# Attention over 77 keys: q's projection put ahead of the previous tile's second half of values, VectorE's normalisation behind the second shift

## The edit

TensorE's step has `project_q` ahead of `values(t - 1, 1)`. On VectorE `sum_inverse(t - 1)` and `normalise(t - 1)` move from behind the first half's shift to behind the second half's, `weight_low` moves from behind `p_low(t, 0)` to in front of `q_low`, and `q_low` comes ahead of the second half's maximum. On ScalarE `q_high` comes ahead of `weight_abs`. No operation is added or removed, and the last step keeps its order.

```diff
@@ ScalarE, step @@
                     exp(t, 0)
                     if past(t, 2):
                         o_high(t - 2, slot(1 - a, OT_JOB))
+                    q_high(t + 1, 1 - a, slot(a, Q_JOB))
                     weight_abs(t + 1)
-                    q_high(t + 1, 1 - a, slot(a, Q_JOB))
                     p_high(t, 0)
@@ VectorE, step @@
                 p_low(t - 1, 1)
                 softmax_max(t, 0)
                 softmax_shift(t, 0)
-                sum_inverse(t - 1)
-                normalise(t - 1)
                 if ahead(t, 2):
                     x_row_low(t + 2, a)
                 if past(t, 2):
                     o_low(t - 2, slot(1 - a, OT_JOB))
+                weight_low(t)
+                q_low(t + 1, 1 - a, slot(a, Q_JOB))
                 softmax_max(t, 1)
-                q_low(t + 1, 1 - a, slot(a, Q_JOB))
                 softmax_shift(t, 1)
+                sum_inverse(t - 1)
+                normalise(t - 1)
                 p_low(t, 0)
-                weight_low(t)
                 weight_amax(t + 2, a, j + 1)
@@ TensorE, step @@
                 score(t, a, 0, b)
-                if is_tile(t, 1):
-                    pe.wait_ge(vals_lo, 4)
-                values(t - 1, 1, b_before)
                 pe.wait_ge(x_turned, 16 * t)
                 if past(t, 3):
                     pe.wait_ge(gated_done, t - 2)
                 project_q(slot(a, Q_JOB))
+                if is_tile(t, 1):
+                    pe.wait_ge(vals_lo, 4)
+                values(t - 1, 1, b_before)
                 score(t, a, 1, b)
```

## What the kernel has to compute

```python
x = x + tanh(g_xattn) * xattn(layernorm(x), ctx, mask, Wq, Wk, Wv, Wo)
x = x + tanh(g_ffn) * ffn(layernorm(x), w_gate, w_up, w_down)

def xattn(H, T, mask, Wq, Wk, Wv, Wo):       # H (2, 2048, 512), T (2, 77, 512), 16 heads of 32
    q = shape(H @ Wq) * 32 ** -0.5
    k = shape(T @ Wk)
    v = shape(T @ Wv)
    scores = einsum('bhqd,bhkd->bhqk', q, k) + (1 - mask) * finfo.min
    attn = softmax(scores)
    return einsum('bhqk,bhkd->bhqd', attn, v) @ Wo

def fp4_quant_dequant(x):                    # blocks of 16 along the last dimension
    scale = max(max(abs(xb)) / 6, 1e-12)
    return GRID[searchsorted(MID, abs(xb / scale))] * sign(xb) * scale

def fp4_linear(x, w):
    return fp4_quant_dequant(x) @ fp4_quant_dequant(w).T

def ffn(x, w_gate, w_up, w_down):            # inner size 1408
    return fp4_linear(silu(fp4_linear(x, w_gate)) * fp4_linear(x, w_up), w_down)
```

## Baseline

| what | value |
|---|---|
| median of 3 runs | 1078.3 us (1078.04 to 1078.62) |
| the profiled execution | 1077.89 us, its span 1076.1 us |
| whole span: PE, DVE, ACT, POOL busy | 94%, 85%, 50%, 43% |
| 100 to 150 us (attention): PE, DVE, ACT, POOL busy | 45.84, 48.26, 42.88, 41.53 of 50 us |
| the same stretch: granted TensorE clock | 1.00 |

### One profiled run, no edit

The page is one execution under the profiler, slowest core; times in us unless marked ns, Lnnn a source line. Parts: engine busy times, 40 slices in busy tenths (PEclk is TensorE's granted clock), DMA queues, the critical chain, the costliest instruction groups (busy, mean ns, idle before and its releaser), DMA issues.

```text
span 1076.1 us, 19421 instructions
## 1 busy us (share of the span) xinstructions
PE 1008.0 (94%) x6372; PEld 535.9 (50%) x6372; DVE 909.7 (85%) x1544; ACT 533.2 (50%) x947; POOL 465.2 (43%) x659
## 2 busy tenths in 40 slices
PE   3878999999999797999999999999999999999998
PEld 3655555555555443444444444444444444444444
DVE  6889999999999768878888888888788878887867
ACT  4768888888888443333433343334333433343221
POOL 3668888878888433222222232233223222322120
PEclk9889999999999998999999999999999999999999
DMA  7766777777774211322232223222322232223213
GB/s 237 127 119 152 170 157 161 156 150 168 152 167 101 46 20 37 70 59 58 46 73 56 56 46 73 65 47 46 73 66 46 47 72 66 46 54 66 66 37 84
DMA packets 278867, 95.22 MB, mean 88 GB/s; under 512 B 262555, under 2 KB 265243, under 8 KB 278837
## 3 DMA queue, kind: packets, MB, share of 16 engines
q1 hardware_dynamic: 277925, 94.59, 41.1%
q10 hardware_dynamic: 912, 0.25, 0.1%
HBM read 21.71 MB, written 8.39 MB: 28 GB/s over the span
## 4 chain that ended last, share of the span: by engine, by line
PE 61%; DVE 1%; ACT 1%; POOL 1%; issue 0%; DMA 0%; SPq 0%; ACTq 0%; DVEq 0%; POOLq 0%
PE down_ps L1684 21%; PE up_ps L1661 20%; PE gate_ps L1661 20%; PE late_ps L1701 1%; DMA hTl<-h_l 0%; DVE h_neg L1500 0%; ACT squares L1346 0%; ACT z L1352 0%; DVE z_x L1456 0%; DVE h_x L1494 0%; POOL f_rstd L1293 0%; SPq L1247 0%; ACT h_h L1381 0%; ACT row L1342 0%; DVE z_amax L1442 0%
## 5 line engine op out<-in xcount | busy, mean ns | idle before, releaser
L1306 POOL TENSOR_TENSOR h_q<-h_neg,h_nscale 128x768 f32<-128x768 f32 (+1 forms) x62 | 99.8, 1610 | 323.4 <-DVE h_neg L1500 323.4
L1661 PE MATMUL gate_ps<-Fh,zTh 128*128 128x512 f16 (+1 forms) x384 | 139.4, 363 | 3.4 <-ACT silu L1369 2.3
L1369 ACT ACTIVATE silu<-gate_ps 128x512 f32<-128x512 f32 (+1 forms) x96 | 53.5, 557 | 178.5 <-PE gate_ps L1661 178.4
L1661 PE MATMUL up_ps<-Fh,zTh 128*128 128x512 f16 (+1 forms) x384 | 139.4, 363 | 2.1 <-DVE h L1477 2.1
L1661 PE MATMUL up_ps<-Fh,zTl 128*128 128x512 f16 (+1 forms) x384 | 139.4, 363 | 0.0
L1661 PE MATMUL gate_ps<-Fl,zTh 128*128 128x512 f16 (+1 forms) x384 | 139.4, 363 | 0.0
L1661 PE MATMUL gate_ps<-Fh,zTl 128*128 128x512 f16 (+1 forms) x384 | 139.4, 363 | 0.0
L1661 PE MATMUL up_ps<-Fl,zTh 128*128 128x512 f16 (+1 forms) x384 | 139.4, 363 | 0.0
L1477 DVE SCALAR_TENSOR_TENSOR h<-up_ps,silu 128x512 f32<-128x512 f32 (+1 forms) x96 | 62.1, 647 | 87.7 <-PE up_ps L1661 86.7
L1684 PE MATMUL down_ps<-Fh,hTh 128*128 128x512 f16 x341 | 130.0, 381 | 4.1 <-DMA hTl<-h_l 4.1
L1684 PE MATMUL down_ps<-Fl,hTh 128*128 128x512 f16 x341 | 130.0, 381 | 0.0
(11 more groups left out here) (222 smaller groups left out, 2484.6 us busy)
## 6 DMA issues: line engine op xcount, KB each, us to landing
w_raw<-in_units SPq DMA_DIRECT2D x33, 256.0 KB, 2.7
X<-in_x SPq DMA_DIRECT2D x32, 256.0 KB, 3.1
out_x<-X SPq DMA_DIRECT2D x32, 256.0 KB, 2.3
X<-in_Wk SPq DMA_DIRECT2D x2, 512.0 KB, 8.0
X<-in_Wq SPq DMA_DIRECT2D x2, 512.0 KB, 9.6
X<-in_Wv SPq DMA_DIRECT2D x1, 1024.0 KB, 10.6
X<-in_Wo SPq DMA_DIRECT2D x1, 1024.0 KB, 11.1
queries<-q_row SPq DMA_TRANSPOSE x64, 3.3
```

The costliest lines, as they stand in the source:

```text
L1306: nc.gpsimd.tensor_tensor(blocks(h_q[:, halves[i]]), blocks(h_neg[:, halves[i]]), block_scalars(h_nscale[:, half_blocks[i]], half_blocks[i ...
L1369: nc.scalar.activation(silu[:, i, 0:width(c)], gate_ps[i][:, 0:width(c)], ACT.Silu, scale=1 / (X_SCALE * W_SCALE)).then_inc(S["silu"], 1)
L1661: last = nc.tensor.matmul(dst[:, 0:width(c)].rearrange("p (u n) -> p u n", n=P), x[:, a, at], w[:, units + first:units + first + count, k, :],
```

## Timing with the edit

Run time went up by 2.2%.

The changed kernel takes 1100.99 us (median of 4 runs, 1100.51 to 1102.54), the one before 1078.41 us (median of 4 runs, 1078.04 to 1078.62): 22.6 us more, ratio 1.0216 with a 95% interval of 1.0198 to 1.0234. The profiled execution took 1100.51 us, its span 1098.7 us.

The account below looks back on a forecast made before the run. A 9.98 us dependence cycle through TensorE's transpose, ScalarE and VectorE was taken to bound the attention loop; 1.62 us added, less about 0.2 and 0.3, gave about 1.1 us over some 29 steps, 32 us: 1110 us, range 1096 to 1118.

Parts of the forecast that it names:

- The cycle over `prob_ps`: Attention loop, second-half transpose to the next through ScalarE and VectorE: 9.98 us per tile before, 11.1 us after the change.
- the three operations: Reciprocal, normalisation and weight_low, put between o_low and the first half's p_low on VectorE: 0.25 + 0.69 + 0.68 = 1.62 us.
- VectorE's part: From o_low down VectorE's list to the first half's p_low, which frees prob_ps for the next transpose: about 3.9 us before.
- 1.62 less 0.3: On VectorE from o_low to p_low: 1.62 us of added work, less about 0.3 us for overlap of neighbours.
- the idle time in front of `o_low`: VectorE would idle before o_low, with only x_row_low left to cover ScalarE's exp and o_high; no size given.
- ScalarE's part: From the second-half transpose through ScalarE's list to o_high: about 6.1 us; about 0.2 us less as o_low starts when o_high ends.
- 29 x 1.1 = 32: Attention loop: some 29 steps each pay about 1.1 us, 32 us in all; the feed-forward is untouched.
- outside the cycle: TensorE doing q's projection in its wait ahead of the old values was claimed not to touch the loop's 9.98 us cycle.
- The way to the other side: ScalarE's leg shortens as much as VectorE's grows; loop falls to VectorE's 9.65 us a tile, 1069 us; faster had chance 0.07.
- The rival of GpSimd's residual add: Raised after the result: GpSimd's add holding up x_row_low sets the loop; cutting it returns 0.8 to 1.0 us per tile.

## Afterwards

### Why the prediction was right

The forecast was 1110 us, in a range of 1096 to 1118, and slower with a chance of 0.89; measured were 1101.0 us, from 1078.4.

**The main cause.** The change takes the reciprocal and the normalisation, 0.88 us of VectorE's time, out of the one place where VectorE has to wait in any case, and puts them on the chain that ends in the second half's transpose, where every microsecond counts. Behind the first half's shift ScalarE does `exp` and `o_high` before VectorE's `o_low` can start, and `q_high` before `q_low` can; in TensorE's old order the scores for the second maximum come no sooner either. Before, the normalisation filled that time. After, `x_row_low` alone is left to fill it. With two kernels that differ in this place alone (both with `weight_low` and `q_low` ahead of the second maximum and TensorE's old order), the time went from 1088.4 to 1114.2 us when the normalisation moved: 25.8 us, and from 10.40 to 11.24 us per tile. Moved by itself in the kernel before, it cost 48.6 us (1127.1 us): 0.88 us per tile for the lost cover, and 0.87 us because `weight_low` then ran into an operation of GpSimd and took 1.55 us in place of 0.68.

**The balance of the parts**, in the order in which they were added: `weight_low`, `q_low` and `q_high` moved, +10.0 us (1088.4); the normalisation moved as well, +25.8 us (1114.2); TensorE's order changed as well, -13.2 us (1101.0). The sum is 22.6 us, the measured difference. The parts hold for this order alone: the same move of the normalisation cost 25.8 us here and 48.6 us by itself.

**The cycle over `prob_ps`: there, but not alone.** The prediction said that second-half transpose, ScalarE's list to `o_high`, VectorE's list from `o_low` to `p_low` of the first half, and the next transpose form a cycle of 9.98 us, and that the three operations put into its last part make it 11.1 us. The changed kernel's trace shows it: VectorE's part went from 3.87 to 5.19 us, the 1.32 us that the forecast had for it (1.62 less 0.3), TensorE stands 1.68 us for `p_low` at these transposes, and the cycle is 10.86 us in that stretch. In this kernel it is the cycle that sets the pace: ScalarE's `exp` starts 0.49 us after VectorE's first shift has ended, held by ScalarE's own list alone. So the number was no luck. But with all three operations put behind `p_low`, out of this cycle, the kernel still took 1097.4 us (10.78 us per tile, 10.91 in the change). A second round is almost as long: VectorE's own list with the wait for ScalarE in it. In the kernel with the three operations behind `p_low`, `exp` waits 0.83 us for the first shift, and it is 2.99 us from that shift to `q_low`, with 1.37 us of VectorE's work to fill them. The prediction named the idle time in front of `o_low` only as a consequence; it is a limit in its own right. For that reason clearing the one cycle gives back only 3.6 us of the 22.6, and 1088.4 us was reached only with the normalisation back in the hole (and TensorE's old order).

**The size: 1.1 us per tile forecast, 0.88 measured.** The step that was off is what ScalarE's part gives back. The prediction took 0.2 us off it; it fell by 0.44 us, from 6.11 to 5.67, since before it had been held by VectorE's shift and by VectorE's list in front of `o_low`. The average per tile went from 10.03 to 10.91 us. From the first `o_low` of the loop to the feed-forward's first `silu` it is 24.7 us more than before, which is what 28 rounds of 0.88 us make; and that first `o_low` started 2.8 us earlier (63.6 and 66.4 us), which the forecast didn't have. 24.7 - 2.8 = 21.9 us, the delay of the `silu`, where the forecast had 29 x 1.1 = 32. What brings the 2.8 us is open.

**TensorE's new order was put down as outside the cycle.** That step was too short, as it gave the new order no worth. It is outside only because q comes in time; with the old order back and the rest of the change kept, q's high part started 1.14 us behind `o_high` in place of 0.48, VectorE waited 0.30 us for it, and the kernel took 13.2 us more, some 9 us of it in the pace and 4 us before the first `o_low`. The gain that the reorder aims at is there, but the normalisation's move costs twice as much.

**The way to the other side**, that ScalarE's part shrinks as much as VectorE's grows, with 1069 us: ScalarE's part did shrink, by a third of the 1.32 us that VectorE's grew.

**The rival of GpSimd's residual add**, which stretches `x_row_low` to 1.6 to 1.7 us in the changed kernel, falls: with the add cut to 16 columns, which leaves the attention's part out of the other 496 columns of x, `x_row_low` took 0.68 us, a wait of 1.11 to 1.14 us for `o_high` came behind it, and the time stayed at 1101.3 us.

Not tried: the whole change with the normalisation left in its old place. In that kernel the values of the tile behind would end only after q's projection, and the normalisation would wait for them; what that costs is open. The 25.8 us were measured with TensorE's old order on both sides, and so show the normalisation's cost there and not in the new order.

### What to carry to other kernels

An operation that stands behind another engine's request may be worth more as cover than as work: before moving it, read what the engine must wait for at that place, and what is left to fill the wait. When a loop is within a few per cent of one engine's busy time, look for every cycle of nearly the loop's length, since taking an operation out of one of them gives back only the distance to the next. And a busy share near 96% doesn't prove that an engine works (VectorE was busy 47.91 of 50 us with GpSimd's long add and 43.02 with the short one, in kernels of 1101.0 and 1101.3 us): compare the durations of the same instruction before and after.

### What the runs showed of the hardware

In these traces a VectorE operation that reads two SBUF tensors of 512 columns, and starts during an operation of GpSimd that does so too, ends 0.55 us after GpSimd's. In the changed kernel GpSimd's add runs from 203.46 to 204.74 us and `x_row_low` from 203.60 to 205.29 us, 1.69 us in place of 0.68; with the normalisation moved alone, GpSimd's subtraction ends at 203.52 us and `weight_low` at 204.07 us, 1.55 us in place of 0.68. The kernel before has it too, in every second round, where the add ends at 216.76 us and `x_row_low` at 217.31 us:

```profile
215.47 1.29 POOL L430 TENSOR_TENSOR X<-gated,X 128x512 f32 x1
...
216.34 0.97 DVE L765 TENSOR_TENSOR zTh<-xn,zTh 128x512 f16<-128x512 f32 x1
```

The normalisation, which reads one of its inputs from PSUM, started during the same kind of add (205.97 us, the add from 205.45 to 206.73 us) and kept its 0.69 us. The other way round GpSimd is the one that waits: in the kernel with all three operations behind `p_low`, `x_row_low` started first, at 202.52 us, and took 0.68 us, and the add that began at 202.55 us took 1.78 us in place of 1.28:

```profile
202.55 1.78 POOL L430 TENSOR_TENSOR X<-gated,X 128x512 f32 x1
```

The Trainium skill's page "SBUF — State Buffer", section "SBUF: two separate sides", describes this as an exclusive lock on a port pair that VectorE and GpSimd share: whichever of a VectorE operation with two SBUF inputs and a GpSimd operation that reads SBUF starts first has it for its whole instruction. The traces agree in both directions, with the numbers above.

The hold is booked as busy time of the engine that waits, and what it costs depends on where it falls. On `x_row_low` it lay inside a wait and cost nothing (1101.3 us without it, 1101.0 with it). On `weight_low`, in a part of the list without a wait, its 0.87 us are half of the 1.74 us per tile that the kernel with the normalisation's move alone lost. So an order on VectorE also decides which of its operations meet GpSimd, and a move can cost more than its own length.
